# Two batches routed together: 23 shared expert blocks for a pair of batches in a two-layer recurrent/attention kernel with experts

**Trace summary.** How to read it: one execution, slowest core, us unless ns; L and a number is a source line. 1 busy time by engine, 2 the same in 40 slices (tenths; PEclk the granted TensorE clock), 3 DMA queues, 4 the chain that set the end, 5 groups by cost and what they waited for, 6 DMA issues and landing times.

```text
span 2900.3 us, 54969 instructions
## 1 busy us (share of the span) xinstructions
PE 2514.9 (87%) x18122; PEld 1770.9 (61%) x18122; DVE 1731.5 (60%) x4229; ACT 1411.9 (49%) x2613; POOL 1328.8 (46%) x1332
## 2 busy tenths in 40 slices
PE   5678888988889898898989888898898989989887
PEld 2556666666666666566666666666666666666644
DVE  3355657566565755656566565655656666565653
ACT  1234554554545454455545455454454545455545
POOL 2545353555535255443544535355443534535211
PEclk6779999999999999999999999999999999999989
DMA  4233334334333333423334333333424334333222
GB/s 121 69 118 99 114 97 119 114 110 126 96 110 108 112 108 109 125 87 114 113 103 122 94 115 102 118 106 110 125 83 120 116 93 123 100 115 97 79 64 70
DMA packets 384822, 306.26 MB, mean 106 GB/s; under 512 B 37440, under 2 KB 376096, under 8 KB 384544
## 3 DMA queue, kind: packets, MB, share of 16 engines
q1 hardware_dynamic: 368160, 269.16, 31.4%
q0 software_dynamic: 16384, 33.59, 4.0%
HBM read 247.15 MB, written 54.39 MB: 104 GB/s over the span
## 4 chain that ended last, share of the span: by engine, by line
PE 52%; issue 18%; POOL 15%; ACT 7%; DVE 7%; DMA 1%; SPq 0%; another core or an unknown queue 0%; POOLq 0%; ACTq 0%; DVEq 0%
PE bank_st L846 6%; PE bank_s L831 6%; PE bank_y L691 5%; PE bank_g L672 5%; PE bank_pv L860 5%; PE bank_h L672 5%; POOL yg L1137 4%; POOL pause_sb L1061 3%; DVE rowmax L1374 2%; PE bank_mix L702 2%; ACT probs L1010 2%; PE bank_mix L743 2%; ACT ks L995 2%; DVE xn L1245 1%; PE bank_mix L765 1%
## 5 line engine op out<-in xcount | busy, mean ns | idle before, releaser
L1374 DVE TENSOR_REDUCE rowmax<-bank_s 128x1 f32<-128x512 f32 x1016 | 699.2, 688 | 446.1 <-PE bank_s L831 388.6
L1010 ACT ACTIVATE probs<-bank_st 128x512 f32<-128x512 f32 x992 | 589.5, 594 | 373.9 <-PE bank_st L846 350.3
L831 PE MATMUL bank_s<-ks,qs 128*128 128x512 f32 x1016 | 451.5, 444 | 122.1 <-DVE rowmax L1374 118.6
L846 PE MATMUL bank_st<-qs,ks 128*128 128x512 f32 x992 | 501.3, 505 | 47.2 <-ACT probs L1010 45.0
L1061 POOL TENSOR_TENSOR pause_sb<-ones_sb,power_sb 128x8 f32<-128x8 f32 x192 | 322.5, 1680 | 197.4 <-DMA ys_d<-y_sb 102.5
L831 PEld LDWEIGHTS bank_s<-ks,qs 128*128 128x128 f32 x1016 | 196.7, 194 | 219.5 <-DVE rowmax L1374 138.6
L846 PEld LDWEIGHTS bank_st<-qs,ks 128*128 128x128 f32 x992 | 190.7, 192 | 168.1 <-ACT probs L1010 107.9
L691 PEld LDWEIGHTS bank_y<-wbuf,hid 128*128 128x128 f32 x1920 | 254.2, 197 | 60.3 <-DVE hid L1268 26.8
L672 PEld LDWEIGHTS bank_h<-xT_sb,wbuf 128*128 128x128 f32 x1920 | 253.7, 195 | 57.0 <-issue 25.4
L672 PEld LDWEIGHTS bank_g<-xT_sb,wbuf 128*128 128x128 f32 x1920 | 260.9, 199 | 41.8 <-issue 23.3
L672 PE MATMUL bank_h<-xT_sb,wbuf 128*128 128x128 f32 x1920 | 267.4, 282 | 18.0 <-DVE th L1256 17.3
(11 more groups left out here) (244 smaller groups left out, 3874.3 us busy)
## 6 DMA issues: line engine op xcount, KB each, us to landing
wbuf<-up SPq DMA_DIRECT2D x480, 128.0 KB
wbuf<-gate SPq DMA_DIRECT2D x480, 128.0 KB
wbuf<-down SPq DMA_DIRECT2D x480, 128.0 KB
xs_sb<-xs_d SPq DMA_DIRECT2D x96, 256.0 KB
ys_d<-y_sb SPq DMA_DIRECT2D x96, 256.0 KB, 2.5
xs_sb<-xs_d SPq DMA_DIRECT2D x32, 192.0 KB
ys_d<-y_sb SPq DMA_DIRECT2D x32, 192.0 KB, 2.6
x_next<-x SPq DMA_DIRECT2D x16, 256.0 KB, 3.2
```

Source lines behind the costliest of these rows:

```text
L831: mm(room(s, b)[:], qs[:, slot, q * P:(q + 1) * P], ks[:, slot, j, :], start=True, stop=True).then_inc(filled[b], 1)
L846: mm(room(s, b)[:], ks[:, slot, j, k * P:(k + 1) * P], qs[:, slot, :], start=True, stop=True).then_inc(filled[b], 1)
L1010: A(probs[:, turn % PRING, h % HG, :], ps[:], ACT.Exp).then_inc(emptied[b], 1)
L1374: v.reduce_max(rowmax[:, h // HG % 2, NT * (h % HG) + q:NT * (h % HG) + q + 1], content(s, b)[:], AX).then_inc(emptied[b], 1)
```

**Timings so far.**

| | us |
|---|---|
| median of 3 runs | 2901.74 (2898.67 to 2910.47) |
| the profiled execution, its own time | 2902.14 |
| its span, first to last instruction | 2900.3 |
| TensorE busy | 2514.9 |
| VectorE busy | 1731.5 |
| ScalarE busy | 1411.9 |
| GpSimd busy | 1328.8 |

**Task.**

```python
x = L0_attn_x                                   # (16, 512, 128)
xn = _layernorm(x)
s = _L0_attn_ref(xn, ...)                       # recurrence with decays, 2 heads of 64
g = _silu(_L0_ffn_ref(xn, Wg, W1, W2, W3))      # 8 experts, 2 per token, softmax weights
x = x + s * g
xn = _layernorm(x)
s = _L1_attn_ref(xn, ...)                       # attention, 16 heads of 8, 512 x 512 scores
g = _silu(_L1_ffn_ref(xn, ...))                 # 8 experts, 2 per token, sigmoid gates, one shared expert
x = x + s * g
```

**Change tried.**

- Two batches n and n+1 (n even) are ranked together (`DUO = 2`). Their 2048 rows need `NB` = 16 + 7 = 23 blocks, 12 units and 6 quads for each pair of batches and layer, where two batches had 2 x 15 blocks, 2 x 8 units and 2 x 4 quads. `rank`, `places`, `fetch`, `weights`, `xT`, `yout` and the routed units belong to the even batch; each batch keeps its own norm, route, scatter, gather, combine and shared expert.
- Rows are kept longer: two `xn` per layer (layer 0's x is loaded straight into it, `x_next` is gone), three `xnT0`, four `x1` (the output is summed into it and stored from it), three `shared_y`, four gate tables, two `headsT`.
- Fewer slots elsewhere: weights 6 to 4, fetched quads 3 to 2, probabilities from 12 tiles of 512 (freed by fours) to 10 (each waited for by itself), `th` gone (the tanh goes into `hid`), `xgate` from two buffers of 512 columns to four of 128.
- Steps are split in the order: `norm` into statistics and `normx`, `route` into choice and `weigh`, `places` into four parts, group norm into `wkv` and `yn`, the key copies of `stack` into four `keys`.
- `rest` leaves out the pause ahead of the first indirect transfer of each eight.
- Every number of the table is another one.

```diff
-NB = 2 * T // P + E - 1
+DUO = 2
+DT = DUO * NT
+NB = 2 * DUO * T // P + E - 1
...
-WRING = 6
-XRING = 3
-PRING = 3
+WRING = 4
+XRING = 2
+PRING = 10
+HRING = 4
+TRING = 3
+SRING = 3
+ORING = 4
+GRING = 4
...
-PERIOD = 167.91
+PERIOD = 150.23
...
-UNIT_START = 4.02
-UNIT_EVERY = 9.78
+UNIT_START = -34.02
+UNIT_EVERY = 10.7
...
+    for i in range(4 * HALF):
+        at = UNIT_START + UNIT_EVERY * i
+        j = i % (2 * HALF)
+        if FIRST <= j < FIRST + FT:
+            unit(odd if i < 2 * HALF else even, 1, j - FIRST, at + (PERIOD if i < 2 * HALF else 0.0))
+        else:
+            layer = int(i >= 2 * HALF)
+            unit(even, layer, (j if j < FIRST else j - FT) + FT * layer, at + 2 * PERIOD * layer)
...
+def unit(d, layer, u, at):
+
+    d[layer, "up", u] = at
+    d[layer, "gate", u] = at + GATE_AFTER
+    p = pair_of(layer, u)
+    if p is not None or u == FT - 1:
+        d[layer, "down", u] = at + DOWN_AFTER
...
-                sp.wait_ge(place_math[layer], PLACED * (n + 1))
+                sp.wait_ge(place_math[layer], PLACED * (n // DUO + 1))
                 if i >= WRING:
 
                     old = LOADS[i - WRING]
                     down = (old[0], old[1], "down", old[3] // 2 + FT * old[1])
                     sp.wait_ge(down_done[old[1]], NUMBER[down] + 1)
...
-                    pe.wait_ge(both_done[layer], n + 1)
+                    pe.wait_ge(both_done[layer], n + DUO)
...
-                    if h % HG == 0 and turn >= PRING:
-
-                        act.wait_ge(pv_done, (turn - PRING) // 2 + 1)
-                    A(probs[:, turn % PRING, h % HG, :], ps[:], ACT.Exp).then_inc(emptied[b], 1)
+                    if tile >= PRING:
+
+                        act.wait_ge(pv_done, (tile - PRING) // (2 * HG) + 1)
+                    A(probs[:, tile % PRING, :], ps[:], ACT.Exp).then_inc(emptied[b], 1)
...
-                if i % REST == 0:
+                if i > 0 and i % REST == 0:
...
+                        if piece >= GRING:
+                            pool.wait_ge(scattered1[piece % GRING], 16 * (piece // GRING))
+                        tt(xgate[:, piece % GRING, :], xn[1][n % 2][:, q, :], wtmp[1][n % GRING][:, 4 + k, q:q + 1].to_broadcast([P, C]),
+                           ALU.mult).then_inc(gated_done, 1)
...
+                elif kind == "normx":
+                    src = (xn[0][n % 2], x1[n % ORING])[layer]
                     dve.wait_ge(rstd_done[layer], n + 1)
```

More of the change, by code:

```diff
@@ L87 @@
-SCATTER_AFTER = 1.7
-FETCH_AFTER = 7.18
-LAYER1_AFTER = 20.48
[L90 to L110, removed]
@@ L140, in due_times @@
[L140 to L159, removed]
@@ L170, in due_times @@
[L170 to L176, removed]
-        for m in range(QUADS):
-            due[layer, "fetch", m] = max(due[layer, "scatter", 2 * NT - 1] + FETCH_AFTER, due[layer, "xT", m] - FETCH_BEFORE)
+    due = [{}, {}]
@@ new lines, in due_times @@
+    for d in due:
+        for i, s in enumerate(mix):
+            d[s] = MIX_START + MIX_EVERY * i
+            if s[1] == "level":
+                d[0, "decays", s[2]] = d[s] - DECAYS_BEFORE
+            elif s[1] in LEVEL and s[2:] != (1,):
+                d[0, "decays", LEVEL[s[1]]] = d[s] - CROSS_BEFORE
+        d[0, "keep"] = d[0, "finish"] - 40.0
+        at = PERIOD + LAYER1_AFTER
+        d[1, "norm"] = d[0, "finish"] + NORM1_AFTER
+        d[1, "normT"] = d[1, "norm"] + NORMT_AFTER
+        d[1, "qk", AQ] = d[1, "normT"] + ROUTE_AFTER
+        d[1, "qk", AK] = d[1, "qk", AQ] + QK_EVERY
+        d[1, "route"] = d[1, "normT"] + ROUTE1_AFTER
+        d[0, "yn"] = d[0, "wkv"] + YN_AFTER
+        attention(d, at)
@@ new lines, in due_times @@
+    for layer in (0, 1):
+        even[layer, "rank"] = odd[layer, "route"] + PERIOD + RANK_AFTER
+        for i in (1, 2, 3):
+            even[layer, "place", i] = even[layer, "rank"] + PLACE_AFTER * i
+        for i in range(DUO * 2 * NT):
+            which = i // (2 * NT)
+            due[which][layer, "scatter", i % (2 * NT)] = even[layer, "rank"] + SCATTER_AFTER + SCATTER_EVERY * i - PERIOD * which
+        last = odd[layer, "scatter", 2 * NT - 1] + PERIOD
+        for m in range(QUADS):
+            even[layer, "fetch", m] = max(last + FETCH_AFTER, even[layer, "xT", m] - FETCH_BEFORE)
+        for which, d in enumerate(due):
+            first = even[layer, "yout", QUADS - 1] - PERIOD * which + GATHER_AFTER
+            if which:
+                first = max(first, even[layer, "finish"] - PERIOD + GATHER_AFTER)
+            for i in range(2 * NT):
+                d[layer, "gather", i] = first + GATHER_EVERY * i
+            d[layer, "combine"] = d[layer, "gather", 2 * NT - 1] + COMBINE_AFTER
+            if layer:
+                d[1, "mixed"] = d[1, "combine"] + 1.0
+                d[1, "finish"] = max(d[1, "outT"] + LAST_AFTER, d[1, "mixed"] + 2.0)
@@ new lines, in due_times @@
+    return due
+def unit(d, layer, u, at):
[4 more added lines that the diff above has]
+        d[layer, "down", u] = at + DOWN_AFTER
+    if p is None:
+        if u == FT - 1:
+            d[1, "shared"] = d[1, "down", u] + YOUT_AFTER
+        return
+    for b in blocks_of(layer, u):
+        d[layer, "weights", b] = at - WEIGHTS_BEFORE + 0.3 * (b % 2)
+    if p % 2 == 0:
+        d[layer, "xT", p // 2] = at - XT_BEFORE
+    if p % 2 or p == PAIRS - 1:
+        d[layer, "yout", p // 2] = at + DOWN_AFTER + YOUT_AFTER
@@ L179, in due_times, with attention @@
+def attention(d, start):
     every = PERIOD / (NG * HG * NT)
@@ L201 @@
 BANKS = MISC + (HB, GB, YB, SB, TB, VB)
-MIXED = ("mixin", "lora", "decay", "proj", "value", "diag", "pair", "level", "cross128", "cross256", "cross512", "wkvsum", "wkv", "wkvT",
+MIXED = ("mixin", "lora", "decay", "proj", "value", "diag", "pair", "level", "cross128", "cross256", "cross512", "wkvsum", "wkv", "yn", "wkvT",
          "finish", "decays")
-PLACED_IN = ("route", "rank", "scatter", "fetch")
+PLACED_IN = ("route", "weigh", "place", "rank", "scatter", "fetch")
 EXPERTS = ("weights", "xT", "up", "gate", "down", "yout", "shared")
@@ L247, in fills @@
         return [VB] if which[1] == 0 else []
-    if kind in ("keep", "load", "mixed", "norm", "decays", "weights", "yout", "shared", "scatter", "fetch", "gather", "combine"):
+    if kind in ("keep", "load", "mixed", "norm", "decays", "weights", "yout", "shared", "scatter", "fetch", "gather", "combine", "normx", "weigh", "place", "yn", "keys"):
         return []
     return [MISC[layer]] * (2 if kind in ("mixin", "decay") else 1)
-PLAN = sorted(((n, *s) for n in range(B) for s in DUE), key=due)
+PLAN = sorted(((n, *s) for n in range(B) for s in DUE[n % DUO]), key=due)
 UPS = [s for s in PLAN if s[2] == "up"]
@@ L1446, in places @@
-                v.tensor_tensor(over[layer][:], upto[layer][:, :, NT - 1:NT].to_broadcast([P, E, NT]),
-                                sizes_sb[:].unsqueeze(1).to_broadcast([P, E, NT]), ALU.is_gt).then_inc(sig, 1)
-                v.tensor_tensor(place[layer][:], upto[layer][:], r[:, 1], ALU.subtract).then_inc(sig, 1)
-                dve.wait_ge(sig, done + 2)
-                count, upto_e, start = (nblk[layer][:, i, :] for i in range(3))
-                v.reduce_sum(count, over[layer][:], AX).then_inc(sig, 1)
```

479 lines of the change are left out of this document (266 added, 213 removed).

**Predicted.** TensorE's work plus its pauses was taken as the bound. Start +54, first three periods -80, twelve periods -228, last mix stage +8 and end -2 sum to -248 us, from 2902 to 2654, range 2575 to 2780.

**Effect.** The kernel now needs 4.8% less time.

The changed kernel takes 2763.34 us (median of four runs, 2758.15 to 2765.45) where the kernel before took 2900.44 beside it: a ratio of 0.9518, 95% interval 0.9492 to 0.9544. It is 4.8% faster; 8.5% were forecast. The profiled execution took 2758.15, 144.0 less than the one of before, in place of 248.

What follows compares the result with a forecast made beforehand.

Steps and rivals of the forecast that it cites:

- So the path is TensorE's work plus the pauses in it.: Steady period: TensorE's 150.5 us of work and about 20 of pauses make 173.0; fewer blocks save 10.4 a batch.
- nearly a second bound: Mix stage's chain, first tanh to sum, 152.8 us: about 154 without the stall and with 7 to the next tanh.
- 1.48 with the turning: TensorE's us per expert block: up, gate and down plus turning of a quad; 112 fewer blocks are 166 us.
- 2.5 put for it: Low TensorE clock behind layer 0's norm stall: 2.5 us a period saved, bounds 0 to 6.7.
- TensorE's matmuls are not the bound: Rival, steady periods: engine chain sets pace, only waits go, 2778; mirror image, blocks go and waits return, 2757; chance 0.13.
- the start: Before the first mix stage: more zeroing, scatters, second batch's norm and choice, units in front; +54 us, first tanh near 94.
- 8.7 us of waits: Steady period: 6.3 us from layer 0's norm stall and its low clock, 2.4 from the other splits.
- First three periods: First three mix-stage periods, 460.1 us now, become 110, 125 and 145: -80, bounds -40 to -100.
- Twelve periods: Steady periods between first tanhs fall from 173.0 to 154 us each: -228 over twelve.
- The end: After the last mix stage, 182.4 us: extra gathers and scatters against earlier units; -2, bounds -40 to +40.
- Counted at zero: Fewer weight slots, probability tiles and quads, longer-kept rows cost 0; GpSimd's removed pauses, 6.6 us a batch, are hidden.

**Why the forecast was right in sign and too large.**

**What failed first.** "So the path is TensorE's work plus the pauses in it." From this the prediction took a block's matmuls off the period one for one. The two runs with fewer matmuls gave +24 and -12 us for 152. The chain of waits that ended last went over matmul groups: it did not show that the time followed from their number. What went from the period along the mix chain, by the traces, is the gap in front of a stage, 19.0 us. The prediction saw the mix chain as "nearly a second bound" with some 7 us behind it; it came out as 155.2 and 2.6. No run puts that one place of the order back, so its worth by itself is not shown.

That TensorE's busy time came out nearly as forecast (13.2 for 12.9 a period) is luck and no evidence for that step. Up, gate and down alone fell from 604.7 to 453.0 us in the twelve periods, 12.6 a period, more than the 10.4 put for whole blocks: 1.81 us a block, where the prediction took 1.48 with the turning. The mean clock rose only from 0.97 to 0.98, so of the 2.5 put for it little can have come. The prediction also read a stretch of 168.0 us as a period; whole ones take 170.5 to 174.4, with 19.0 us of pauses in the mean and not 17.5. And it put 1.6 us of waiting on the norm of layer 1, which waits 1.1; the rest of the 128.5 falls in the first periods.

The rival "TensorE's matmuls are not the bound" fits the runs with fewer matmuls better, and its times, 2757 and 2778, lie around the measured 2763. That too is luck: its periods, 162.6 and 164.3, are farther from the measured 157.8 than the forecast's 154, and the error is made up in the start, the first three periods and the end, which it took over from the forecast. Nor is it the whole: more matmuls do cost (+76 for 174, +149 with VectorE's part). The Trainium skill's rule in "Perfetto Trace Analysis", section "Identifying the Most-Contended Engine", to distrust matmul busy time, agrees with the two runs of fewer matmuls (+24 and -12 us); a loads' share of 61% and room on TensorE would also have made +76 a surprise.

**The pauses went elsewhere.** 8.7 us of waits were to go from a period (6.2 of them TensorE pauses, 2.5 clock). VectorE's wait for `rstd` did go: over the run it is 4.2 us, where it was 128.5. TensorE's pauses fell by 2.1. In their place the odd batch's period has the routing of two batches on VectorE and then sixteen scatters among the levels on GpSimd. The second period suggests that something other than TensorE sets an odd period: TensorE is busy only 121.3 us of it, and it takes 155.2, near the 164.8 of a period with 144.9. That it is the routing is read from the trace and not shown by a run; for the scatters it is doubtful, since fewer pauses among them did not shorten the later odd periods.

**First three periods (+33 over the forecast).** The first came as forecast (107.0 for 110), the third nearly (151.0 for 145). The second was put at 125, because it has no experts of layer 1. It took 155.2. The size of the miss is that of this one period.

**Twelve periods (+45).** 3.8 us a period, the pauses that stayed.

**The end (+31).** The last scatter of the last pair, and the first gather behind its experts:

```profile
2605.91 1.01 POOL L1195 DMA_INDIRECT xs_d<-xgate,index  x1 [0.28 <-POOL xgate L1189]
...
2715.08 0.99 POOL L1207 DMA_INDIRECT yg<-ys_d,index  x1 [108.16 <-issue]
```

From the sum of layer 0 to the end of the experts lie 2715.1 - 2544.6 = 170.5 us, where it was 2871.8 - 2717.9 = 153.9: +16.6 where -27 was put (scatters +12, earlier units -39). Twelve units can't start before all sixteen scatters (2605.9), and the four more of them were not listed in the forecast. The second round of gathers cost 12.7, half of the 25 put for it.

**Counted at zero.** In the new order no cost of the slots shows: over the run SyncE's queue waits more for a `down` (395.6 us before), TensorE hardly for weights.

```profile
SPq L630 <- PE bank_y L747: 860.1, 145, 17.8
```

TensorE waits 2.4 us in all for weights at up and gate, three times. In the old order the same slots cost 63 us, so the zero, as far as it held, held because the order changed with them; no run gives the new order its old slots back. The pauses were wrong: put back they cost 50 us.

**The parts don't add up.** Undone one at a time in the new order, work, pause and norm cost 149, 50 and 38 us, 237 for a gain of 120. Done one at a time in the old order, matmuls left out, 12 blocks, the pause and the slots gave +24, +98, -5 and +63: not one of those tried was a gain. The gain belongs to the parts together with an order made for them. How much of it the order alone would give was not measured, nor the longer-kept rows by themselves, nor the split norm in the old order.

**What to carry to other kernels.**

Where five engines work off fixed orders side by side, a cost that is taken away need not be time saved, and a cost that is added need not be hidden: at one place in the order the one can be nothing and the other most of its size. Before a saving is priced from busy time, it is worth looking at a stretch of the same profile in which that engine has less to do, such as the start. That look alone can mislead: the second period of the kernel before has less for every engine, and is shorter than a steady one by as much as TensorE is busy less (14.9 and 15.8 us), just as the wrong step would have it.

```profile
173.67:329.26 155.59, 136.01 (x999) 99.45 (x999) 96.45 (x240) 68.55 (x126) 70.03 (x72) 0.95 0.36 106
```

A run that leaves out that engine's work alone is the test. And where stages of a chain follow each other, look for what stands in the engines' orders between the end of one and the start of the next: here that gap fell by more than the period did. Bunching work of two batches frees it in one period and crowds it in another, so cost the crowded one on each engine.

**What the hardware showed unexpectedly.**

Less work for TensorE came with a lower clock: with fewer matmuls the mean granted clock was 0.93 in place of 0.96 in the old order, and 0.92 in place of 0.95 in the new one. In the old order, periods with the same 1060 matmuls took 169.9 us at a mean granted clock of 0.98 and 175.0 at 0.93, and TensorE was busy 146.6 and 153.1 us in them. In the kernel before, periods with the same 1132 matmuls took 170.5 at 0.99 and 174.4 at 0.96, with TensorE busy 151.8 and 155.6. There the whole difference is busy time, and in the run with fewer matmuls the pauses of the longer period are the shorter ones (21.9 against 23.4 us). So more busy time at a lower clock shows in the period nearly in full, where fewer matmuls did not shorten it. What brings the clock down in one period and not in the next, these runs don't show.

Eight indirect gathers issued by GpSimd without a break went with waits of ScalarE of 3.3 to 5.0 us without a releasing instruction; in the changed kernel, with a pause of 1.67 after every third, there were none on ScalarE. What in the transfers holds the other engines up is open.
